# A decoder on one core: the block-scaled feed-forward and the norm behind it, batch by batch inside the first cross-attention

### Which function is being tuned?

```python
x = x + _L0_attn_ref(_layernorm(x), ...)
x = x + _L0_xattn_ref(_layernorm(x), ctx_1024, ...)   # 16 heads of 64, 361 context rows, softmax
x = x + _L0_ffn_ref(_layernorm(x), ...)               # below
x = x + _L1_attn_ref(_layernorm(x), ...)              # 16 heads of 16, causal, relative bias
x = x + _L1_xattn_ref(_layernorm(x), ctx_1024, ...)
x = x + _L1_ffn_ref(_layernorm(x), ...)

def _L0_ffn_ref(x, weight, bias, delta_w, delta_act):
    def mxfp4_pseudo_quant(x, delta):                  # blocks of 32 numbers of a row
        amax = jnp.max(jnp.abs(xb), axis=-1, keepdims=True)
        scale = jnp.exp2(jnp.floor(jnp.log2(amax)) - 2.0) * jnp.exp2(0.5 * jnp.tanh(4.0 * delta))
        xs = xb / scale
        return scale * jnp.sign(xs) * _fp4_round(jnp.clip(jnp.abs(xs), 0.0, 6.0))
    return jnp.einsum('bsd,od->bso', mxfp4_pseudo_quant(x, delta_act), w_q) + bias
```

### Which lines change?

The feed-forward and the norm behind it are done for one batch at a time, two batches behind the cross-attention, in pieces that stand at the beginning of VectorE's slots p = 2 to 7 (the addition of the product stands at the end of slot p = 1). TensorE gets two transposes in slot p = 0, the product (two matrix products of 256 columns) in p = 1 and two more transposes in p = 4, ScalarE the copies behind them. The reciprocal deviation is now GpSimd's, an addition and a power of -0.5 (`rstd_of`), and no longer a square root on ScalarE and a reciprocal on VectorE. The relative bias is loaded and mirrored in the first batch of the cross-attention. Batches 14 and 15 end inside the first part of the self-attention, and the parked weights of the last feed-forward are loaded behind the self-attention instead of ahead of it.

```diff
             sp.wait_ge(l0_x, NG)
             load_ctx(0)
-            with sp.Fori(1, B) as b:
-                sp.wait_ge(xa_ct, KD * b)
-                load_ctx(ds(b, 1))
-
-            sp.wait_ge(xa_x, B + 1)
+            sp.wait_ge(xa_ct, KD)
+            load_ctx(1)
             sp.dma_start(mirror[:], a["mirror"]).then_inc(relb_in, 16)
             for j in range(4):
                 for c in range(2):
@@ -554,6 +556,23 @@
                     sp.dma_start(relb[:, j, 2 * c:2 * c + 2, :], src).then_inc(relb_in, 16)
             sp.dma_start(bproj[:], a["L1_attn_b_proj"].partition_broadcast(T)).then_inc(relb_in, 16)
             sp.dma_start(bv1[:], a["L1_attn_b_attn"][2 * D:3 * D].partition_broadcast(T)).then_inc(relb_in, 16)
+            with sp.Fori(2, B) as b:
+                sp.wait_ge(xa_ct, KD * b)
+                load_ctx(ds(b, 1))
+
+            def load_1(b, r):
+
+                src, m = a["ctx_1024"][b], a["mask_BxS2_ik1"][b]
+                if len(src.shape) == 3:
+                    src, m = src.rearrange("a s d -> (a s) d"), m.rearrange("a s -> (a s)")
+                for k, (k0, n) in enumerate(KS):
+                    sp.dma_start(xc[0:n, r, k, :], src[k0:k0 + n, :]).then_inc(xc_in[r], 16)
+                sp.dma_start(mask_i[:, r, :], m.partition_broadcast(T)).then_inc(xc_in[r], 16)
+
+            sp.wait_ge(xa_x, B + 1)
+            for r in range(G):
+                load_1(r, r)
+            sp.wait_ge(a1_x, B)
...
+            def rstd_of(event, part):
+
+                nonlocal links
+                links += 1
+                pool.wait_ge(ff_v, event)
+                rstd = frstd[:, part:part + 1]
+                nc.gpsimd.tensor_tensor(rstd, fmoments[:, part, 1:2], eps[0:T, :], ALU.add).then_inc(pool_link, 1)
+                pool.wait_ge(pool_link, links)
+                nc.gpsimd.tensor_tensor(rstd, rstd, minus_half[0:T, :], ALU.pow).then_inc(ff_r, 1)
+
+            def row_with_bias(j):
+
+                pool.wait_ge(ff_q, 2 * j + 2)
+                nc.gpsimd.tensor_tensor(x[:, j, :], x[:, j, :], bproj[:], ALU.add).then_inc(a1_rows, 1)
+
             pool.wait_ge(relb_in, 16 * RELB_DMAS)
-            for g in range(NG):
-                pool.wait_ge(ln_z, NG + g + 1)
-                rows_g = x[:, G * g:G * g + G, :]
-                nc.gpsimd.tensor_tensor(rows_g, rows_g, bproj[:].unsqueeze(1).broadcast_to([T, G, D]), ALU.add).then_inc(a1_rows, 1)
+            rstd_of(1, 0)
+            for j in range(B - 1):
+                rstd_of(2 * j + 2, 1)
+                rstd_of(2 * j + 3, 0)
+                row_with_bias(j)
+                if j == B - 2:
+                    pool.wait_ge(xa_x, B + 1)
+                    for n, (part, value) in enumerate(((v1z[:], 0.0), (ones1[:, 0, 0:DH1], 1.0), (ones1[:, 1, DH1:], 1.0),
+                                                       (ones1[:, 0, DH1:], 0.0), (ones1[:, 1, 0:DH1], 0.0))):
+                        nc.gpsimd.memset(part, value).then_inc(a1_ones, 1)
+                        pool.wait_ge(a1_ones, n + 1)
             for b in range(B):
                 for j in range(4):
                     pool.wait_ge(a1_max, 4 * b + j + 1)
                     heads = s1[:, b % 2, j, :].rearrange("q (h k) -> q h k", h=4)
                     nc.gpsimd.tensor_tensor(heads, heads, mx1[:, b % 2, j, :].unsqueeze(2).broadcast_to([T, 4, T]),
                                             ALU.subtract).then_inc(a1_sub, 1)
+                if b == 1:
+                    rstd_of(2 * B, 1)
+                    row_with_bias(B - 1)
...
+            def both_transposes(src):
+
+                for k in range(KD):
+                    mm = pe.transpose(bank[W_BANK][:, k * T:(k + 1) * T], src[:, k * P:(k + 1) * P], ident[0:T, 0:T])
+                mm.then_inc(ff_t, 1)
+
+            def block_transposes(j):
+
+                pe.wait_ge(ff_q, 2 * j + 1)
+                if isinstance(j, int) and j:
+                    pe.wait_ge(ff_c, 2 * j)
+                both_transposes(fq)
+
+            def block_product(j):
+
+                pe.wait_ge(ff_c, 2 * j + 1)
+                for k in range(KD):
+                    mm = pe.matmul(bank[W_BANK][0:T, 0:D], fqT[:, k, :], wffn[:, k, :], start=(k == 0), stop=(k == KD - 1))
+                mm.then_inc(ff_mm, 1)
+
+            def row_transposes_2(j):
+
+                pe.wait_ge(ff_q, 2 * j + 2)
+                both_transposes(z_row)
+
+            def mirrored(j):
+
+                pe.wait_ge(relb_in, 16 * RELB_DMAS)
+                at_least(pe, a1_sb, j)
+                pe.matmul(bank[W_BANK][0:T, 0:4 * T], mirror[:], relb[:, j].rearrange("q h k -> q (h k)"), start=True,
+                          stop=True).then_inc(a1_rb, 1)
+
             def pe_pair(i, n):
                 b, pair, p, odd, starts, ends = place(i, n)
                 final = ends and odd
@@ -933,6 +992,8 @@
                 if final:
                     pe.wait_ge(xa_kl, pair + 1)
                 score_pair(p, odd)
+                if p == 1 and not starts:
+                    block_product(b - 2)
                 if odd and not ends:
                     at_least(pe, xa_ol, pair - 2)
                     queries(p, 2 * T * i + 2 * T, bank[O_BANK])
@@ -945,8 +1006,17 @@
                     pe.wait_ge(xa_p, 2 * pair)
                     at_least(pe, xa_pT, pair - 1)
                     transposed_pair((p - 1) % PAIRS0)
+                if p == 0 and not starts:
+                    block_transposes(b - 2)
+                if p == 4 and not starts:
+                    pe.wait_ge(xa_x, b + 1)
+                    row_transposes_2(b - 2)
+                if starts and not odd and p < 4:
+                    mirrored(p)
                 if p == 2 and not (starts and not odd):
                     pe.wait_ge(xa_ol, pair - 2)
+                    if not starts:
+                        pe.wait_ge(ff_x, b - 1)
                     output_product(bank[W_BANK])
                 if p in V_SLOT and p != 1 and not (final and p >= 6):
                     values_slot(b, p, odd)
@@ -965,6 +1035,10 @@
                     values_slot(b, p, odd)
                 if not ends and p in (5, 6):
                     k = p - 5
+                    if k == 0 and starts and not odd:
+                        pe.wait_ge(a1_sb, 4)
+                    if k == 0 and not starts:
+                        pe.wait_ge(ff_c, 2 * b - 2)
                     if k == 0:
                         pe.wait_ge(xa_x, b + 1)
...
             transposed_pair(PAIRS0 - 1)
+            block_transposes(B - 2)
             pe.wait_ge(xa_ol, LASTP - 2)
             weighted_pair(PAIRS0 - 2)
             pe.wait_ge(xa_pT, LASTP)
             pe.wait_ge(xa_ol, LASTP - 1)
             weighted_pair(PAIRS0 - 1)
-            pe.wait_ge(xa_ol, LASTP)
-            output_product(bank[W_BANK])
-            pe.wait_ge(xa_x, B + 1)
-
-
-            with pe.Fori(0, NG) as g:
-                pe.wait_ge(ff_q, g + 1)
-                transposes(u, 0, ff_t)
-                pe.wait_ge(ff_c, KD * g + KD)
-                pe.wait_ge(ff_x, g + 1)
-                for t in range(G):
-                    for k in range(KD):
-                        mm = pe.matmul(bank[4 + t][0:T, 0:D], fqT[:, k, t * T:(t + 1) * T], wffn[:, k, :],
-                                       start=(k == 0), stop=(k == KD - 1))
-                    mm.then_inc(ff_mm, 1)
-            pe.wait_ge(ff_x, NG + 1)
-
-            all_transposes(2)
-
-
-            pe.wait_ge(relb_in, 16 * RELB_DMAS)
-            for j in range(4):
-                mm = pe.matmul(bank[j][0:T, 0:4 * T], mirror[:], relb[:, j].rearrange("q h k -> q (h k)"), start=True, stop=True)
-            mm.then_inc(a1_rb, 1)
+            block_product(B - 2)
...
             keys_projected(0)
             queries_projected(0)
+            pe.wait_ge(xa_ol, LASTP)
+            pe.wait_ge(ff_x, B - 1)
+            output_product(bank[W_BANK])
             values_projected(0)
             head_scores(0)
+            pe.wait_ge(xa_x, B + 1)
+            row_transposes_2(B - 2)
             keys_projected(1)
             values_projected(1)
+            block_transposes(B - 1)
             for b in range(B):
                 if b + 1 < B:
                     head_scores(b + 1)
@@ -1154,8 +1220,13 @@
                 heads_transposed(b, 1)
                 if b:
                     heads_output(b - 1)
+                else:
+                    block_product(B - 1)
                 heads_transposed(b, 2)
                 heads_transposed(b, 3)
+                if b == 1:
+                    pe.wait_ge(a1_x, 1)
+                    row_transposes_2(B - 1)
...
+            def blocks_copied(j):
+
+                act.wait_ge(ff_t, 2 * j + 1)
+                nc.scalar.copy(fqT[:], bank[W_BANK][:, 0:KD * T].rearrange("d (k q) -> d k q", k=KD)).then_inc(ff_c, 1)
+
+            def rows_copied(j, dst):
+
+                act.wait_ge(ff_t, 2 * j + 2)
```

(223 more changed lines are left out.)

51 lines of the change are left out of this document (20 added, 31 removed).

### What did one profiled run look like?

The page is one execution under the profiler, slowest core; times in us unless marked ns, Lnnn a source line. Parts: engine busy times, 40 slices in busy tenths (PEclk is TensorE's granted clock), DMA queues, the critical chain, the costliest instruction groups (busy, mean ns, idle before and its releaser), DMA issues.

```text
span 1537.6 us, 27248 instructions
## 1 busy us (share of the span) xinstructions
PE 1295.6 (84%) x9826; PEld 1099.3 (71%) x9826; DVE 1028.9 (67%) x2389; ACT 741.0 (48%) x1801; POOL 226.8 (15%) x235
## 2 busy tenths in 40 slices
PE   3989798976999999999999999973479977969419
PEld 3979787876888888888888888752257755759409
DVE  5865575545566666666666666658849986885974
ACT  4442324234555555566655665541146653425563
POOL 3334252524000000000000000000044441000100
PEclk9999898987999999999999999986579998989759
DMA  8100101030000000000000000002100000300001
GB/s 270 47 3 4 38 1 42 0 130 20 10 11 11 11 10 10 10 10 10 10 10 10 10 10 0 1 15 71 50 5 3 2 2 28 107 27 1 0 0 44
DMA packets 34522, 40.45 MB, mean 26 GB/s; under 512 B 4890, under 2 KB 29067, under 8 KB 34443
## 3 DMA queue, kind: packets, MB, share of 16 engines
q1 hardware_dynamic: 33614, 39.24, 8.4%
q10 hardware_dynamic: 828, 0.14, 0.1%
HBM read 35.36 MB, written 4.01 MB: 26 GB/s over the span
## 4 chain that ended last, share of the span: by engine, by line
PE 58%; DVE 14%; issue 4%; ACT 3%; DVEq 0%; POOL 0%; ACTq 0%; POOLq 0%
PE bank L718 10%; PE bank L719 8%; PE bank L720 8%; PE bank L925 5%; PE bank L909 5%; PE bank L917 4%; PE bank L885 4%; DVE amax L2242 2%; PE bank L1110 2%; PE bank L1126 1%; DVE z L1754 1%; PE bank L1140 1%; PE bank L871 1%; PE bank L1076 1%; PE bank L1065 1%
## 5 line engine op out<-in xcount | busy, mean ns | idle before, releaser
L1505 ACT ACTIVATE prob<-bank,nmx 100x361 f32<-100x361 f32 x256 | 142.5, 560 | 124.4 <-DVE nmx L2040 124.4
L2040 DVE TENSOR_REDUCE nmx<-bank 100x1 f32<-100x361 f32 x256 | 124.7, 528 | 44.5 <-PE bank L909 34.0
L1996 DVE TENSOR_TENSOR oTl<-bank,oTh 128x100 fp32r<-128x100 f32 x128 | 33.3, 260 | 120.1 <-ACT oTh L1491 120.1
L661 POOL MEMSET v1z<- 100x1024 f32 x1 | 1.0, 951 | 733.1 <-DVE x L2103 733.1
L718 PE MATMUL bank<-cxTh,wxkh 128*128 128x362 f32 x256 | 99.2, 387 | 0.8 <-DVE kTl L1997 0.7
L925 PE MATMUL bank<-pT,vv 128*64 128x100 f32 (+1 forms) x1536 | 95.5, 260 | 0.7 <-DVE oTl L1996 0.7
L925 PEld LDWEIGHTS bank<-pT,vv 128*64 128x64 f32 (+1 forms) x1536 | 70.3, 138 | 35.9 <-issue 23.2
L2057 DVE TENSOR_SCALAR prob<-prob,rsum 100x361 f32<-100x361 f32 x256 | 92.9, 405 | 4.5
L1491 ACT CAST oTh<-bank 128x100 fp32r<-128x100 f32 x128 | 31.7, 248 | 128.6 <-PE bank L925 128.6
L917 PE MATMUL bank<-ident,prob 100*128 100x100 f32 (+1 forms) x768 | 89.6, 252 | 1.9 <-DVE prob L2057 1.9
L917 PEld LDWEIGHTS bank<-ident,prob 100*128 100x128 f32 (+1 forms) x768 | 84.4, 151 | 7.3 <-DVE prob L2057 2.7
(11 more groups left out here) (378 smaller groups left out, 3776.9 us busy)
## 6 DMA issues: line engine op xcount, KB each, us to landing
cx<-in_ctx_dram SPq DMA_DIRECT2D x32, 128.0 KB, 2.0
xc<-in_ctx_dram SPq DMA_DIRECT2D x32, 128.0 KB
parked_weights<-parking SPq DMA_DIRECT2D x9, 256.0 KB, 5.5
mask_i<-in_mask_BxS_ik_dram SPq DMA_DIRECT2D x16, 141.0 KB
w<-in_L_attn_W_dram SPq DMA_DIRECT2D x2, 1024.0 KB, 13.5
cx<-in_ctx_dram SPq DMA_DIRECT2D x16, 105.0 KB, 2.0
xc<-in_ctx_dram SPq DMA_DIRECT2D x16, 105.0 KB
x<-in_x_dram SPq DMA_DIRECT2D x4, 400.0 KB
```

Source lines behind the costliest of these rows:

```text
L1505: nc.scalar.activation(prob[:, h % 4, :], bank[S_BANKS[e]][0:T, 0:S], ACT.Exp, bias=nmx[:, h:h + 1], accum_out=psum_[:, h:h + 1]).then_inc ...
L2040: nc.vector.tensor_reduce(nmx[:, h:h + 1], bank[S_BANKS[e]][0:T, 0:S], AX_X, ALU.max, negate=True).then_inc(xa_max, 1)
```

### How long did it take before?

| | |
|---|---|
| time, median of 3 runs | 1540.61 us (1540.37 to 1542.14) |
| profiled execution: its own time | 1539.43 us |
| profiled execution: span | 1537.6 us |
| busy share PE / DVE / ACT / POOL | 84% / 67% / 48% / 15% |
| chain that ended last | PE 58%, DVE 14%, issue 4%, ACT 3% |

### Did it help?

The edit saved 3.6% of the run time.

The kernel took 1484.91 us (median of 4 runs, 1483.51 to 1487.75), against 1540.49 us for the kernel before, timed with it: a ratio of 0.9641, 95% interval 0.9624 to 0.9659. That is 55.6 us less.

A forecast was written before the change was run, and what follows sets the result against it. The prediction took TensorE as the bound in the cross-attention, where the change acts first. About 100 us saved, less 23 for TensorE's pieces and 13 for VectorE's, gave 64 us less: 1477 us, range 1458 to 1500.

The forecast's parts named there:

- about 100 of 120 us go: Between the cross-attention's last weighted values and the self-attention's first exponent: of 120 us about 20 stay, about 100 go.
- TensorE is the bound, its pieces cost 23 us: Cross-attention: TensorE, busy 298.45 of 300 us, pays 20 us for 15 batches' products and transposes, 3 for mirrored bias.
- VectorE's longer pieces cost 0.9 us a batch: Cross-attention slots 5 to 7: VectorE pieces of 1 to 1.6 us hold up the low half, 13 us in all.
- The other side: Cross-attention: VectorE's pieces wholly in TensorE's way, 96 us, with 23 us outweigh the 100; about 1560 us; slower given 0.04.

### Why was the prediction right in direction and size, and where its sum was wrong?

The change takes the block-scaled feed-forward and the norm behind it out of a stage of their own and does them batch by batch inside the cross-attention. The kernel went from 1540.49 to 1484.91 us; 1477 us had been predicted, with a range of 1458 to 1500.

**The main cause.** Before, the stretch between the cross-attention's last weighted values and the self-attention's first exponent took 116.98 us, in which TensorE was busy 55.19 us at a mean granted clock of 0.65 and VectorE 86.88 us: most of the time one waited for the other. After, it takes 20.57 us, as all of its work but the last two batches' stands inside the cross-attention. These 96.4 us are the gain. The cross-attention pays back 42.4 us of them, and 96.4 - 42.4 is 54.0, close to the 55.6 us measured. Behind the first exponent nothing got faster (394.6 and 394.8 us). No run separates what each part of the change gives to the 96.4 us (the work of the batches, the square root moved to GpSimd, the early relative bias); mirroring the bias alone stood 5.21 us in the chain of the kernel before.

**The step "about 100 of 120 us go"** held: 96.4 us. The prediction counted from 1022.8 us, where the weighted values of the last pair but one begin; the last pair's end at 1026.0, so 117 us stood there and not 120. What stays is mostly one row of work for the last batch. Its output product ends at 1079.6, and then additions, statistics, GpSimd's power and thirteen quantisation operations stand between it and the first scores on VectorE. The chain of waits of the kernel after:

```profile
1079.66 0.43 DVE x L2078
...
1081.65 0.56 POOL frstd L673
1082.23 1.71 DVE un L2124
...
1087.24 0.44 DVE fa L2141
...
1088.52 0.96 DVE s L2248 x2
```

The normalising operation (`un`) took 1.71 us there and 0.40 in a round of the loop, so 1.3 us of this row are not the operation's usual length.

**The step "TensorE is the bound, its pieces cost 23 us"** was right in mechanism and too large in size. The prediction put 20 us for the products and transposes of 15 batches and 3 us for the mirrored bias. With these products and transposes alone added to the kernel before, for 14 batches, a round of two batches went from 79.62 to 81.81 us, 1.1 us a batch, and the kernel took 12.8 us more. The sum had taken 1.35 us a batch, reckoned from single records in a stretch at a mean clock of 0.65. Records overlap: in a round of the kernel after, the product's records alone cover 1.1 us a batch and those of the transposes 0.7, 1.8 us together. What the mirrored bias cost was not measured by itself.

**What was missing from the sum** is a stop of VectorE at each jump of its loop. At each of the five jumps back VectorE stood 3.3 us without a releaser, TensorE then waited up to 1.6 us for the bank of the values, and a round took 1.84 us more. Moved on in VectorE's program, to instruction 864, by 65 increments of a semaphore at its start, the same loop had no gap and the kernel took 1474.55 us, 10.4 less; with the rounds written out it took 1476.5 us, 8.4 less. With a loop of the same 291 instructions at the same place, 799, and none of the change's work, the kernel before took 1551.53 us, 11.8 us more, with gaps of up to 3.9 us. So 8 to 10 us of the kernel's 1485 are paid for where a loop lies, not for what it does.

That VectorE fetches instructions in the gap is read from the queue: in the kernel after it carried 25 packets between 560 and 990 us, five to a round and two of them inside the gap looked at, and in the kernel before, and in the kernel after with its loop moved, none.

The Trainium skill, page Runtime: NRT & Kernel Launch, section Instruction fetch mechanics, says that most engines hold two blocks of 256 instructions, refilled in sequence, and that a taken branch to a target outside them stalls for a fetch. The runs here agree in this: the queue of instructions carried 25 packets more exactly where the gaps were, and 291 instructions from 799 gave gaps where the same 291 from 864 gave none. By that rule 291 instructions touch three blocks only if one ends within their first 35; as an estimate from the page's figure, a block would end between 799 and 834. A loop of 285 from 1058 gave no gap, which leaves the rule only the edges of that stretch (799 to 802 or 831 to 834). Where exactly the blocks end was not measured.

**The step "VectorE's longer pieces cost 0.9 us a batch"** was about right. With the loop moved, so that it has no gap, a round takes 83.37 us, and with TensorE's pieces alone 81.81. The 1.56 us between them are 0.8 us a batch. That is a remainder, in which ScalarE's and GpSimd's pieces are too; with VectorE's pieces on 32 of 256 columns a round fell by 1.2 us, so most of it is their length. The waits agree: in the kernel after TensorE waits for VectorE's low half (`oTl`) 12 times between 480 and 1000 us, up to 0.8 us.

**By rounds:** 79.62 + 2.19 (TensorE's pieces) + 1.56 (the remainder, mostly the length of VectorE's pieces) + 1.84 (the gap) = 85.21 us. The parts were also tried together: with short pieces and the rounds written out, 82.2 us were expected and 82.33 measured. The six distances between conversions around the loop, five of them with a jump, make 30.6 of the 42.4 us. Of the other 11.8 us, 7.2 lie between the last conversion and the last weighted values: TensorE's pieces alone make 1.1 of these, and shorter pieces of VectorE took 3.5 back. Another 2.3 lie between the six distances and the last conversion, and 2.2 in the first round, where the mirrored bias is; these were not taken apart.

**How near the sum came is in part luck.** It came out at 64 us and 55.6 were measured. The gap, some 9 us, was not in it, and TensorE's products and transposes stood in it about 6 us too high (20 us against 12.8 for 14 of the 15 batches), so that two errors largely cancelled.

**The other side,** that VectorE's pieces stand wholly in TensorE's way, did not come: VectorE's work rose by 11.7 us a round and at most 1.56 of it reached the round. Much of the rest went into waits that VectorE had, above all for ScalarE's cast (101.9 us between 480 and 1000 us before, 51.4 after).

### What carries over to other kernels?

A stage in which two engines alternate at a low clock is worth spreading over a stage with one full engine: here 96.4 us went for 42.4. Price the pieces on the full engine by how much a round lengthens, as a run with these pieces alone shows it, and not by adding up durations of records. Pieces on an engine with room are not free when they are long: here they cost 1.2 us a round by their length. When a loop body grows, look for an "issue" wait at the jump and count the packets of the instruction queue in that stretch of both traces: written out, or begun at another place, the same loop was worth 8 to 10 us.

### What did the runs show of the hardware?

- A loop of VectorE with 291 instructions that begins at instruction 799 stood 3.3 to 3.9 us at each jump back and moved 25 more packets of instructions, of about 8 KB each, in five jumps. The same loop at 864 did not, nor did 285 instructions at 864 or 1058, nor 201 at 780.
- Increments of a semaphore are not free on VectorE: with 65 of them at the start its first operation began at 7.96 us and with 194 at 19.59 us, 90 ns each. In the middle of the cross-attention 84 of them a round did not lengthen it (79.60 us against 79.62), since VectorE had room.
- GpSimd's power of -0.5 on 100 numbers took 0.55 us and the addition ahead of it 0.19 to 0.27 us. At the last batch, where VectorE had only one operation of 0.38 us to do meanwhile, it waited 0.7 us for them.
- The subtraction and multiplication of 100 x 256 numbers (`un`) took VectorE 0.40 us in a round of the loop, and 1.69 us at 1082.23 us, while GpSimd added the bias to a row (0.73 us) and filled `v1z` (0.95 us). In the kernel before, sixteen such operations (`z`) took 0.79 us on average while GpSimd added the bias to its groups. That GpSimd's work is the cause was not tried by itself.
